# A conditioned attention and MLP block: load order, split modulation and moved work in the opening

### What is the reference?

```python
ada = (silu(cond_BD) @ Wada.T + bada).reshape(Bs, 1, 6, Cx)
gamma1, gamma2, scale1, scale2, shift1, shift2 = [ada[:, :, i, :] for i in range(6)]
def attn(xin):
    qkv = xin @ Wqkv.T + concatenate([q_bias, 0, v_bias])      # q, k, v per head
    sm = exp(minimum(scale_mul_log, log(100.0)))
    qn = q / maximum(norm(q), 1e-12) * sm
    kn = k / maximum(norm(k), 1e-12)
    p = softmax(qn @ kn.T + attn_bias)
    return (p @ v) @ Wproj.T + bproj
x = x + attn(_ln(x) * (scale1 + 1.0) + shift1) * gamma1
h = gelu_tanh((_ln(x) * (scale2 + 1.0) + shift2) @ Wfc1.T + bfc1)
x = x + (h @ Wfc2.T + bfc2) * gamma2
```

### Which lines change?

The loads are ordered anew: the first half (k = 0) and the second (k = 1) of the modulation and of the q/k weights go on two queues, and the scale row and the mask follow later; x and out are laid out token-major outside the kernel, so that a token's batches are contiguous. The first pair is modulated and split batch by batch; the second pair's high parts, the second modulation and the raw gamma row go to ScalarE, the third pair's normalisation and the gamma row's bias to GpSimd. The first scores wait for batch 0 alone; the second pair's batch 1 projection and the third pair's transposes come behind them. The output projection's weights are split at the end of the first body. The second group of dummies has 7 matmuls for 11.

```diff
-WARM = (10, 11)
+WARM = (10, 7)
...
             load_x(0)
-            sp.dma_start(wada[:, :, 3 * C:4 * C], wada_in[:, :, 3 * C:4 * C]).then_inc(l_ada, 16)
-            sp.dma_start(wq_raw[:, :, 0:2 * C], wqkv_in[:, :, 0:2 * C]).then_inc(l_qk, 16)
-            sp.dma_start(row[:, ROW_QB:], rows[ROW_QB:].partition_broadcast(P)).then_inc(l_rowq, 16)
-            sp.dma_start(mask_t[:, :], maskT).then_inc(l_mask, 16)
+            sp.dma_start(wada[:, 0, 2 * C:4 * C], wada_in[:, 0, 2 * C:4 * C]).then_inc(l_ada, 16)
+            sp.dma_start(wq_raw[:, 0, 0:2 * C], wqkv_in[:, 0, 0:2 * C]).then_inc(l_qk, 16)
             load_x(1)
+            sp.dma_start(row[0:64, ROW_QB:ROW_SML], rows[ROW_QB:ROW_SML].partition_broadcast(64)).then_inc(l_rowq, 16)
             sp.dma_start(wq_raw[:, :, 2 * C:], wqkv_in[:, :, 2 * C:]).then_inc(l_v, 16)
             load_x(2)
+            sp.dma_start(row[:, ROW_SML:], rows[ROW_SML:].partition_broadcast(P)).then_inc(l_sml, 16)
+            sp.dma_start(mask_t[:, :], maskT).then_inc(l_mask, 16)
             sp.dma_start(wada[:, :, 4 * C:], wada_in[:, :, 4 * C:]).then_inc(l_ada2, 16)
+            sp.dma_start(wada[:, :, 0:2 * C], wada_in[:, :, 0:2 * C]).then_inc(l_gada, 16)
             sp.dma_start(row[:, 0:ROW_QB], rows[0:ROW_QB].partition_broadcast(P)).then_inc(l_row, 16)
-            sp.dma_start(wada[:, :, 0:2 * C], wada_in[:, :, 0:2 * C]).then_inc(l_gada, 16)
+            sp.dma_start(wp_raw[:, :, :], wprojT.rearrange("(k p) n -> p k n", p=P)).then_inc(l_proj, 16)
             sp.dma_start(bada_row[:, :], bada_rows.partition_broadcast(B)).then_inc(l_bada, 16)
-            sp.dma_start(wp_raw[:, :, :], wprojT.rearrange("(k p) n -> p k n", p=P)).then_inc(l_proj, 16)
             for n in range(3, len(X_PARTS)):
...
             act.dma_start(col[:, :], cols).then_inc(l_col, 16)
-            act.dma_start(wada[:, :, 2 * C:3 * C], wada_in[:, :, 2 * C:3 * C]).then_inc(l_ada, 16)
+            act.dma_start(wada[:, 1, 2 * C:4 * C], wada_in[:, 1, 2 * C:4 * C]).then_inc(l_ada, 16)
             act.dma_start(cst[:, :], consts).then_inc(l_cst, 16)
-
-            def modulate(at, n, t, ready, bank=b_t):
+            act.dma_start(wq_raw[:, 1, 0:2 * C], wqkv_in[:, 1, 0:2 * C]).then_inc(l_qk1, 16)
...
+                    modulate(at.ahead(2), 0, t_done, xm_ready, b_pv)
...
+                    act.wait_ge(l_proj, 16)
+                    nc.scalar.activation(wp_hi[:, :, :], wp_raw[:, :, :], ACT.Copy).then_inc(s_wphi, 1)
...
-            weights_high(slice(0, 2 * C), l_qk, s_wqhi)
+            act.wait_ge(l_qk, 16)
+            nc.scalar.activation(wq_hi[:, 0, 0:2 * C], wq_raw[:, 0, 0:2 * C], ACT.Copy).then_inc(s_wqhi, 1)
+            act.wait_ge(l_qk1, 16)
+            nc.scalar.activation(wq_hi[:, 1, 0:2 * C], wq_raw[:, 1, 0:2 * C], ACT.Copy).then_inc(s_wqhi1, 1)
+
             act.wait_ge(s_mod1, 1)
-            modulate(zero(), 0, t_done, xm_ready)
-            weights_high(slice(2 * C, 3 * C), l_v, s_wvhi)
-            act.wait_ge(s_sml, 1)
-            nc.scalar.activation(sm_row[:, :], sm_row[:, :], ACT.Exp).then_inc(s_sm, 1)
-            act.wait_ge(l_cst, 16)
+            modulate(zero(), 0, t_done, xm_ready, batches=(0,))
+            act.wait_ge(s_half, 1)
+            nc.scalar.activation(xm_hi[:, :, 0:P], xm[:, :, 0:P], ACT.Copy).then_inc(s_halfhi, 1)
+            modulate(zero(), 0, t_done, xm_ready, batches=(1,))
+            xm_ready.wait(act, zero())
+            nc.scalar.activation(xm_hi[:, :, P:TOK], xm[:, :, P:TOK], ACT.Copy).then_inc(xm_hi_ready.sem, 1)
+            act.wait_ge(l_v, 16)
...
-                squares(zero(), 0)
-                squares(zero(), 1)
                 v_out(zero())
+                act.wait_ge(l_cst, 16)
+                act.wait_ge(s_ada2, 1)
+                act.wait_ge(s_one_more, 1)
+                for m in range(2 * KT):
+                    bias = one_more[:, m:m + 1] if m < KT else col[:, COL_BADA + 2 * KT + m:COL_BADA + 2 * KT + m + 1]
+                    last = nc.scalar.activation(mod[:, 2 + m // KT, m % KT, :], b_ada[1][:, m * B:(m + 1) * B], ACT.Identity, bias=bias)
+                last.then_inc(s_mod2, 1)
                 modulate(zero(1), 0, t_done, xm_ready, b_s[1])
+                xm_high(zero(1), xm_ready, xm_hi_ready)
+                act.wait_ge(s_adarow, 1)
+                nc.scalar.activation(ada_row[:, :], b_s[3][0:B, :], ACT.Copy).then_inc(s_rawrow, 1)
                 for b in range(2):
                     qk_high(zero(), b)
                 squares(zero(1), 0)
-                act.wait_ge(l_proj, 16)
-                nc.scalar.activation(wp_hi[:, :, :], wp_raw[:, :, :], ACT.Copy).then_inc(s_wphi, 1)
-                squares(zero(1), 1)
-                modulate(zero(2), 0, t_done, xm_ready)
                 act.wait_ge(s_mod2, 1)
                 phase1(general)
...
+                    pool.wait_ge(s_rawrow, 1)
+                    pool.wait_ge(l_bada, 16)
+                    nc.gpsimd.tensor_tensor(ada_row[:, :], ada_row[:, :], bada_row[:, :], ALU.add).then_inc(s_arow, 1)
...
+                    pool.wait_ge(s_wphi, 1)
+                    sub(wp_lo[:, :, :], wp_raw[:, :, :], wp_hi[:, :, :]).then_inc(s_wp, 1)
...
+                pool.wait_ge(s_rstd1, 1)
+                xm_lo_ready.wait(pool, zero(1))
+                normalise(zero(2))
...
-            dve.wait_ge(l_rowq, 16)
+            modulation(0, s_ada1, s_mod1)
+            dve.wait_ge(s_wqhi, 1)
+            nc.vector.tensor_tensor(wq_lo[:, 0, 0:2 * C], wq_raw[:, 0, 0:2 * C], wq_hi[:, 0, 0:2 * C].bitcast(f32),
+                                    ALU.subtract).then_inc(s_wq, 1)
+            stats_x(1)
+            dve.wait_ge(s_halfhi, 1)
+            nc.vector.tensor_tensor(xm_lo[:, :, 0:P], xm[:, :, 0:P], xm_hi[:, :, 0:P].bitcast(f32), ALU.subtract).then_inc(s_halflo, 1)
+            xm_hi_ready.wait(dve, zero())
+            nc.vector.tensor_tensor(xm_lo[:, :, P:TOK], xm[:, :, P:TOK], xm_hi[:, :, P:TOK].bitcast(f32),
+                                    ALU.subtract).then_inc(xm_lo_ready.sem, 1)
+            stats_x(2)
+            dve.wait_ge(l_sml, 16)
             nc.vector.tensor_scalar(sm_row[:, :], row[:, ROW_SML:ROW_SML + H], LOG100, None, ALU.min).then_inc(s_sml, 1)
-            nc.vector.tensor_scalar(ok[:, P:P + H], row[:, ROW_SML:ROW_SML + H], SAFE_LOG, None, ALU.is_le, ALU.add, accum_out=ok_n[:, 1:2])
-            modulation(0, s_ada1, s_mod1)
-            dve.wait_ge(l_mask, 16)
-            link(nc.vector.tensor_scalar(ok[:, 0:P], mask_t[:, :], 0.0, None, ALU.is_equal, ALU.add, accum_out=ok_n[:, 0:1]))
-            nc.vector.tensor_tensor(ok_n[:, 2:3], ok_n[:, 0:1], ok_n[:, 1:2], ALU.add).then_inc(s_okn, 1)
-            dve.wait_ge(s_wqhi, 1)
-            nc.vector.tensor_tensor(wq_lo[:, :, 0:2 * C], wq_raw[:, :, 0:2 * C], wq_hi[:, :, 0:2 * C].bitcast(f32),
-                                    ALU.subtract).then_inc(s_wq, 1)
-            dve.wait_ge(s_okp, 1)
-            nc.vector.tensor_scalar(flag[:, :], b_flag[0:1, 0:1], float(P * P + P * H), None, ALU.is_ge).then_inc(s_flag, 1)
-            split_xm(zero(), xm_ready, xm_hi_ready, xm_lo_ready)
-            stats_x(1)
-            stats_x(2)
+            nc.vector.tensor_scalar(ok[:, P:P + H], row[:, ROW_SML:ROW_SML + H], SAFE_LOG, None, ALU.is_gt, ALU.add,
+                                    accum_out=ok_n[:, 1:2]).then_inc(s_okn, 1)
             link(rstds(0, 2, 8))
             dve.sem_inc(s_rstd1, 1)
+            norm_sums(zero(), 0)
+            dve.wait_ge(s_okp, 1)
+            nc.vector.tensor_scalar(flag[:, :], b_flag[0:1, 0:1], 0.0, None, ALU.is_equal).then_inc(s_flag, 1)
+            last = norm_sums(zero(), 1)
             t_done.wait(dve, zero())
             normalise(zero(1), 0, xhat_ready)
             dve.wait_ge(s_sm, 1)
-            norm_sums(zero(), 0)
-            norms(norm_sums(zero(), 1))
+            norms(last)
             qk_norm(zero(), 0)
             qk_norm(zero(), 1)
-            v_done.wait(dve, zero())
-            split_xm(zero(1), xm_ready, xm_hi_ready, xm_lo_ready)
-            t_done.wait(dve, zero(1))
-            normalise(zero(2), 0, xhat_ready)
-            modulation(1, s_ada2, s_mod2)
+            split_xm(zero(1), xm_ready, xm_hi_ready, xm_lo_ready, False)
             for b in range(2):
                 qk_low(zero(), b)
-            dve.wait_ge(s_adarow, 1)
-            dve.wait_ge(l_bada, 16)
-            nc.vector.tensor_tensor(ada_row[:, :], b_pv[0:B, :], bada_row[:, :], ALU.add).then_inc(s_arow, 1)
             norm_sums(zero(1), 0)
 
...
-                if b == 0:
-                    xm_hi_ready.wait(pe, at)
-                    xm_lo_ready.wait(pe, at)
-                if not at.first():
-                    qkn_ready.wait(pe, at.ahead(-1), b + 1)
-                accumulate(b_qk[b][:, :], by_token(b, [(wq_hi[:, k, 0:2 * C], wq_lo[:, k, 0:2 * C]) for k in range(KT)]), stop=False)
```

(144 more changed lines are left out.)

7 lines of the change are left out of this document (3 added, 4 removed).

### What does the profiler show before the change?

How to read it: one execution, slowest core, us unless ns; L and a number is a source line. 1 busy time by engine, 2 the same in 40 slices (tenths; PEclk the granted TensorE clock), 3 DMA queues, 4 the chain that set the end, 5 groups by cost and what they waited for, 6 DMA issues and landing times.

```text
span 232.8 us, 6144 instructions
## 1 busy us (share of the span) xinstructions
PE 215.4 (93%) x2251; PEld 194.9 (84%) x2251; DVE 178.5 (77%) x490; ACT 138.2 (59%) x318; POOL 101.1 (43%) x93
## 2 busy tenths in 40 slices
PE   6699987989999999989998989999999999999993
PEld 5578675778888887869787879999999999999992
DVE  5698979987676888899985567898756698655574
ACT  2315598788998888888987693525252525252300
POOL 3340314118275481925129440944364434353473
PEclk9769999999999999999999999999999999999998
DMA  6999137000000000000000044001010101010102
GB/s 195 298 370 375 62 77 290 3 3 0 1 0 0 0 0 0 4 1 0 3 3 1 3 180 183 0 4 45 0 45 0 45 0 45 0 45 3 46 1 93
DMA packets 9077, 14.12 MB, mean 61 GB/s; under 512 B 688, under 2 KB 7248, under 8 KB 8928
## 3 DMA queue, kind: packets, MB, share of 16 engines
q1 hardware_dynamic: 8496, 13.51, 16.8%
q10 hardware_dynamic: 560, 0.35, 0.6%
HBM read 11.73 MB, written 2.13 MB: 60 GB/s over the span
## 4 chain that ended last, share of the span: by engine, by line
PE 69%; DVE 15%; ACT 7%; issue 3%; DMA 3%; SPq 1%; ACTq 0%; DVEq 0%
PE bank L974 50%; PE bank L1036 5%; PE bank L1007 3%; DMA row<-in_rows 3%; PE bank L1044 2%; ACT wada L323 2%; PE bank L1138 2%; PE bank L964 2%; PE bank L1021 2%; DVE n L705 1%; DVE o_lo L750 1%; DVE qm_lo L735 1%; PE bank L1050 1%; DVE bn L663 1%; DVE o L744 1%
## 5 line engine op out<-in xcount | busy, mean ns | idle before, releaser
L351 ACT ACTIVATE prob<-bank,col 128x256 f32<-128x256 f32 x64 | 26.7, 472 | 44.5 <-PE bank L974 44.5
L465 POOL TENSOR_TENSOR hid_lo<-prob,hid_hi 128x512 fp32r<-128x512 f32 x16 | 20.9, 1322 | 48.6 <-DVE hid_hi L885 48.6
L974 PE MATMUL bank<-xm_hi,w_hi 128*128 128x256 f32 x128 | 36.9, 288 | 0.1
L974 PE MATMUL bank<-w_hi,hid_hi 128*128 128x256 f32 x128 | 36.2, 283 | 0.0
L974 PE MATMUL bank<-xm_hi,w_lo 128*128 128x256 f32 x128 | 36.1, 282 | 0.0
L974 PE MATMUL bank<-xm_lo,w_hi 128*128 128x256 f32 x128 | 36.0, 282 | 0.0
L974 PE MATMUL bank<-w_hi,hid_lo 128*128 128x256 f32 x128 | 35.8, 279 | 0.0
L974 PE MATMUL bank<-w_lo,hid_hi 128*128 128x256 f32 x128 | 35.7, 279 | 0.0
L885 DVE CAST hid_hi<-prob 128x512 fp32r<-128x512 f32 x32 | 17.3, 559 | 12.8 <-PE bank L974 12.4
L483 POOL TENSOR_TENSOR vm<-vst,row 128x256 f32<-128x256 f32 x16 | 12.5, 785 | 28.5 <-DVE qkn L724 23.3
L974 PEld LDWEIGHTS bank<-xm_hi,w_hi 128*128 128x128 f32 x128 | 24.1, 188 | 0.9 <-issue 0.9
(11 more groups left out here) (129 smaller groups left out, 555.0 us busy)
## 6 DMA issues: line engine op xcount, KB each, us to landing
gam<-gammas_scratch SPq DMA_DIRECT2D x4, 512.0 KB, 5.7
gam<-gammas_scratch SPq DMA_DIRECT2D x1, 2048.0 KB, 6.8
out<-xs SPq DMA_DIRECT2D x7, 256.0 KB, 2.2
xs<-in_x SPq DMA_DIRECT2D x3, 512.0 KB, 9.5
wada<-in_wadaT SPq DMA_DIRECT2D x2, 512.0 KB, 9.3
w_raw<-in_wfc1T SPq DMA_DIRECT2D x1, 1024.0 KB, 12.7
gam<-in_wfc2T SPq DMA_DIRECT2D x1, 1024.0 KB, 14.3
xs<-in_x SPq DMA_DIRECT2D x2, 256.0 KB, 5.1
```

Source lines behind the costliest of these rows:

```text
L351: last = nc.scalar.activation(hid[:, n, :], unit_bank(at, u)[:, t * TOK:(t + 1) * TOK], ACT.Gelu_apprx_tanh, bias=col[:, COL_B1 + n:COL_B1 ...
L465: return nc.gpsimd.tensor_tensor(dst, whole, hi.bitcast(f32), ALU.subtract)
L974: last = nc.tensor.matmul(dst, a, w, start=start and n == 0, stop=stop and n == len(steps) - 1)
```

### How long did it take before?

| | before |
|---|---|
| time, median of 3 | 234.56 us |
| time of the profiled execution | 234.56 us |
| its span | 232.8 us |
| PE busy | 215.4 us (93%) |
| DVE busy | 178.5 us (77%) |
| ACT busy | 138.2 us (59%) |
| POOL busy | 101.1 us (43%) |
| mean granted TensorE clock | 0.982 |

### Faster or slower?

Run time went down by 1.2%.

The changed kernel took 231.49 us (median of 4 runs, 230.97 to 231.78), the kernel before, in the same comparison, 234.24 us: a ratio of 0.9875 (95% interval 0.9849 to 0.9901), 2.75 us less.

The account below looks back on a forecast made before the run. The prediction took the opening to be bound by successive waits for a load, TensorE's warm-up and VectorE. A 4.8 us lead less 1.4 for the weights leaves 3.4: 234.56 - 3.4 = 231.2 us, range 228.4 to 233.6.

Parts of the forecast that it names:

- The row and the dummies off the path: Opening: bias row leaves the path, seven dummies (3.2 us) follow transposes ending at 8.9; first projections end some 3.5 us earlier.
- First scores near 24.6: End of the opening: first scores start near 24.6 where they stood at 29.82, about 5 us earlier.
- the wait for one batch alone: Ahead of the first scores: they wait for one batch only; a reason for the earlier start, given no size of its own.
- less work for VectorE: Opening: VectorE loses a normalisation (1.14 us), two roundings, the second modulation and gamma row, estimated 3 us in all.
- The second body near 38.2 but for the weights: Start of the second attention body: could begin near 38.2 instead of 43.02, before the wait for the projection weights.
- the projection and the transposes moved behind the first scores: First body: about 2 us of TensorE work now behind the first scores, mostly where TensorE had been waiting; part given back.
- The wait for the projection weights, 1.4 us: Before the second body: TensorE waits for weights rounded at the first body's end, giving about 1.4 us back.
- the case for a slower kernel: TensorE idles between shorter pieces, clock stays at 0.50 past the projections, late weights lose the lead: about 236; slower 0.08.
- Later bodies and the MLP are unchanged.: Behind the opening and the second body's start: later attention bodies and the MLP neither gain nor lose time.

### Why the forecast time came out, and which steps of it did not

**Main cause.** 2.75 us were gained. The larger part, about 1.5 us, comes from the swap of two ScalarE steps in the attention bodies: ScalarE rounds the next input before it copies v out of its bank. Alone in the kernel before, the swap made 232.70 of 234.21 us, and with the old order put back behind the first body the changed kernel took 233.01 us instead of 231.49. The rest, 1.2 us (234.21 to 233.01), is everything else in the change, and not the opening alone. In the profiles of the kernels before and after, the lead was 0.89 us at the second body's first values; it grew by 1.30 us over the bodies behind them and by another 0.7 us in the MLP. No cause was found for the last of these. The rebuilt opening brings the first scores 4.35 us forward (29.82 to 25.47) and loses most of that before the second body's first values. The 0.89 us also hold the swap in the first body: alone in the kernel before, it shortened the way from the first scores to the first body's last values from 12.19 to 11.72 us.

**The row and the dummies off the path.** The prediction had the first projection start at about 12.1, and the first projections end 3.5 us earlier. It started at 12.65, against 15.82 before, and ScalarE took up its result 3.3 us earlier (14.36 for 17.68). The step held, with two sizes that were off and partly made up for each other. The transposes ahead of the dummies ended at 10.25 and not at 8.9: the condition's columns reached VectorE 0.9 us later than in the kernel before, and the four transposes took 1.08 us for 0.63, at a granted clock of 0.69 between 8 and 10 us for 0.82.

```profile
3.28 0.18 DVE L813 TENSOR_SCALAR sig<-col 128x32 f32<-128x32 f32 x1 [1.50 <-DMA col<-in_cols]
```

is the first use of the columns in the kernel before, and in the changed one it is

```profile
4.19 0.18 DVE L856 TENSOR_SCALAR sig<-col 128x32 f32<-128x32 f32 x1 [2.41 <-DMA col<-in_cols]
```

The seven dummies, from 9.91 to the first projection, took 2.7 us and not 3.2. But fewer dummies alone are worth little. With eleven again the changed kernel took 231.99 us, 0.5 us more, hardly clear of the noise, and not 1.8 (4 x 0.46). The changed kernel's timeline has room for them, since VectorE took up the first squares only at 17.08, 2.1 us after ScalarE had them.

```profile
17.08 0.69 DVE L746 TENSOR_REDUCE n<-sq 128x32 f32<-128x512 f32 x1 [0.15 <-DVE rstd L687]
```

**First scores near 24.6.** They started at 25.47. Of the two reasons given, the wait for one batch alone shows in the trace: VectorE was at the second batch's low parts until 26.44, so the wait for both would have cost about 1 us more. The other, less work for VectorE, fits its busy time between 10 and 16 us (4.53 us for 5.83), but no run tested it alone. The sum was 0.9 us too large.

**The second body near 38.2 but for the weights.** The first body's last values started at 38.79 and take 1.08 us, so 39.9. Between the first scores and these values 1.1 us of lead was lost (4.35 to 3.22), where the prediction's own times lose 0.4 (5.2 to 4.8). It put this down to the projection and the transposes moved behind the first scores. The first body changed on ScalarE and VectorE too, and no run separates the two.

**The wait for the projection weights, 1.4 us.** TensorE waited 1.92 us, and the prediction put no price on the clock behind it. The stretch from the first body's last values to the second's first ones, in seven profiles:

| kernel | us | clock 41 to 46 us |
|---|---|---|
| before | 6.52 | 1.00 |
| changed | 8.85 | 0.69 |
| changed, old output layout | 8.78 | 0.67 |
| changed, old ScalarE order | 7.73 | 1.00 |
| changed, eleven dummies | 7.74 | 1.00 |
| changed, wait moved to the projection | 6.56 | 1.00 |
| changed, weights rounded ahead | 6.58 | 1.00 |

In four of these the wait was there, 1.83 to 1.92 us long. The wait itself costs 1.2 us (7.74 for 6.56) and the low clock, where it comes, 1.1 us more (8.85 for 7.74). With the wait moved to the first projection the kernel took 230.42 us instead of 231.49, and with the weights rounded ahead of the first body 229.90 us. The mechanism was forecast. The clock was named only in the case for a slower kernel, which had it stay at 0.50 past the first projections. That did not happen (the granted clock was 0.82 between 10 and 16 us); in the profile of the changed kernel the low clock came after the wait for the weights instead.

**"Later bodies and the MLP are unchanged."** This step failed. The prediction was worked out from the opening's part of the diff, and overlooked the swap in the body. In place of 0, the bodies behind the second's first values gained 1.3 us (88.47 to 87.17) and the MLP 0.7 us. This made up for the opening, whose lead was 1.23 us at the second body's first scores and 0.89 us at its first values, where 3.4 were forecast.

**Part of the match is luck.** 231.2 was forecast and 231.49 measured, by two errors that mostly cancel: 2.5 us too much up to the second body's first values, and nothing for the 2.0 us that came behind them. The kernel before also measured 234.24 us beside the changed one, 0.3 us less than the 234.56 from which the forecast was taken; the gain was 2.75 us for 3.4.

**Why so small a swap counts.** Each engine has a program of its own, in order. The copy of v is needed late, by GpSimd. The rounded input is needed at once, by VectorE's low half, which waited 0.52 us for it in the middle body of the kernel before. That low half stands ahead of the scaling of q and k, whose result TensorE transposes next. The Trainium skill, "PSUM — Partial Sum Buffer" (Engine vs sequencer instructions), calls the queues of ScalarE, VectorE and GpSimd strict FIFO; the trace agrees for ScalarE: `vst` (v's copy) and `xm_hi` (the rounded input) start in the order in which they are written, at 74.37 and 74.85, and swapped at 73.76 and 73.24.

**Left open.** From the last values to the end, the lead grows by another 0.7 us (2.19 to 2.9), a quarter of the whole gain. TensorE is busy throughout between 170 and 220 us in both: 11.8 us per pair before and 11.7 after. The kernel before with the new order alone has 11.8, all kernels built on the changed one have 11.7. The output's old layout was put back and is not the cause (11.7 with it, 231.67 us); nothing else was tried.

### What carries over to other kernels?

Read a diff of an opening for what it does inside the loop: two swapped ScalarE steps of 0.6 us, in a body that seven pairs run, were worth 1.5 us here. Of the 4.35 us by which the first scores moved, 0.9 us was left at the second body's first values. Where one engine makes two results, make first the one whose reader stands ahead of the engine that sets the pace. And work put off to a later point (here the weights' rounding) needs its wait at its first use, or the idle time can cost twice, once as a wait and once as a lower clock.

### What did the runs show of the hardware?

A wait of TensorE under 2 us was followed, in two of four executions that had one, by a fall of the granted clock from 2.4 to 1.2 GHz. After waits of 1.92 and 1.83 us ahead of the second body the granted clock of 41 to 46 us was 0.69 and 0.67 (the changed kernel, and the one with the old output layout). By single microseconds it was 1.00 through the wait, which ended at 41.8, and 0.50 from 43 to 46 us, in both. After the same wait of 1.83 us it stayed at 1.00 in the kernel with the old ScalarE order and in the one with eleven dummies. What decides between the two outcomes is open. This is the timeline of the kernel with the old order, and its stretch:

```profile
41.81 0.39 PE L1070 MATMUL bank<-qm_hi,kn_hi 32*128 32x256 f32 x4 [1.83 <-POOL wp_lo L501]
```

```profile
41.00:46.00 5.00, 4.13 (x66) 3.63 (x66) 3.51 (x20) 3.00 (x7) 1.14 (x2) 1.00 0.00 0
```

In the changed kernel, matmuls with 256 columns followed each other at 0.21 us there and not at 0.12 us. The Trainium skill, "TensorE: Matmul & The Clock Gate" (Why this matters for your kernels), warns of idle gaps between bursts of matmuls, longer ones than these, after which the clock falls back. The rows agree in part: it fell after two of the four waits, and these were shorter than the gaps of the page.

In the opening, too, executions differed: the same sixteen matmuls of the first modulation took 1.85 us in the changed kernel's profile and 3.43 us in two others, and there the first scores came at 26.69 and 27.43 and not at 25.47.
